# Four graph layers on one chip: the last two layers worked by pairs of items

### Which function is being tuned?

```python
adj_tri = jnp.triu(adj, k=1)
diag_mask = jnp.triu(adj, k=0) - adj_tri
h = hidden_state
for l in range(2):
    m_left = jnp.einsum('bsh,oh->bso', h, W_left[l])
    m_right = jnp.einsum('bsh,oh->bso', h, W_right[l])
    u_left = jnp.einsum('bih,bjh->bij', h, m_left) / sqrt(384)
    u_right = jnp.einsum('bih,bjh->bij', h, m_right) / sqrt(384)
    u = u_left * adj_tri + u_left * diag_mask + u_right * jnp.swapaxes(adj_tri, 1, 2)
    delta = jnp.exp(u) * adj
    attention = delta / (jnp.sum(delta, axis=2, keepdims=True) + 1e-10)
    h_lin = jnp.einsum('bsh,oh->bso', h, W_lin[l]) + b_lin[l]
    ctx = jnp.matmul(attention, h_lin)
    h = jax.nn.relu(_layer_norm(ctx, ln_a[l], ln_b[l]))
x = _layernorm(x + h)
```

### What was edited?

In the last stage two items are worked together in the even steps, both on TensorE and in the masks, exponentials, denominators and scales. The scores of an item are four products of 32 output rows and 96 columns a chunk, in place of two with 64 rows and 128 columns; what is left out belongs to a quarter whose mask is zero. The context of a pair is four 64x64 products. To that end the even items' values and turned deltas stand on the opposite half of the partitions. TensorE's list in the even step is: scores of both, value of one, features, transposes of both deltas, input transpose, contexts of both; in the odd step: features, input transpose, value. The special lists for the end are mostly gone.

```diff
-                    for c in range(C):
-                        for half in halves:
-                            out2 = bank[half, u_bank(n), 0:2 * N].rearrange("p (m j) -> p m j", m=2)
-                            last = nc.tensor.matmul(out2, whole(n)[:, c, half], m_kept[:, us, :, c, j, half],
-                                                    start=(c == 0), stop=(c == C - 1))
-                    last.then_inc(u_ready.sem, 1)
+                    for j in range(2):
+                        at = U_AT + j * P
+                        for c in range(C):
+                            for part, cols in enumerate((slice(0, N + N // 2), slice(N // 2, 2 * N))):
+                                for g in range(2):
+                                    rows = slice(g * N + part * N // 2, g * N + (part + 1) * N // 2)
+                                    both = m_kept[:, us, c, j, g].rearrange("p m n -> p (m n)")
+                                    last = nc.tensor.matmul(bank[rows, PAIR_BANK, at + cols.start:at + cols.stop],
+                                                            whole(first + j)[:, c, rows], both[:, cols],
+                                                            start=(c == 0), stop=(c == C - 1))
+                    last.then_inc(u_ready.sem, 2)
...
-                    last = nc.tensor.matmul(bank[:, rel_ctx_bank(n), 0:D], delta_t[:, b], lin_values[:, b],
-                                            start=True, stop=True)
+                def contexts(first):
+                    pe.wait_ge(*delta_parts_ready.upto(first + 1))
...
+                    for g in range(2):
+                        for j in range(2):
+                            keys = halves[g if j else 1 - g]
+                            last = nc.tensor.matmul(bank[halves[g], PAIR_CTX[j], 0:D], delta_t[keys, j],
+                                                    lin_values[keys, j], start=True, stop=True)
+                    last.then_inc(ctx_ready.sem, 2)
...
                 def body(s, item):
-                    if s > RUN:
-                        return end(s)
-                    n = item(4)
-                    if n is not None:
-                        product(n)
-                    m, first = batch_at(s, item)
-                    if first is not None:
-                        features(first, m, (1, 2) if (first, m) == (2 * RUN, 1) else range(C))
-                    if n is not None:
-                        transpose_delta(n)
+                    first, ended = item(4), s % 2 == 0 and item(4) is not None
+                    m, batch = batch_at(s, item)
+                    if ended:
+                        products(first)
+                    if s % 2 == 0 and item(3) is not None:
+                        lin(item(3))
+                    if batch is not None:
+                        features(batch, m, (1, 2) if (batch, m) == (2 * RUN, 1) else range(C))
+                    if ended:
+                        transpose_deltas(first)
                     if own_input(s, item) is not None:
                         transpose_x(item(0))
-                    if item(3) is not None:
-                        if item(3) % PAIRS == 0:
-                            weights_split(item(3) // PAIRS, 2)
-                        value(item(3), 0, lin_bank(item(3)))
-                    if n is not None:
-                        context(n)
+                    if s % 2 and item(3) is not None:
+                        lin(item(3))
+                    if ended:
+                        contexts(first)
...
+                def pair_exponentials(first):
...
+                    nc.scalar.activation(expo[:, :, 0:N], logits[:, :, 0:N], ACT.Exp, scale=1.0 / TEMPER
+                                         ).then_inc(exp_ready.sem, 2)
+                def take_deltas(first):
...
+                    both = bank[:, PAIR_BANK, TURNED_AT:TURNED_AT + 2 * P].rearrange("p (x n) -> p x n", n=N)
+                    for keys, of in ((halves[0], slice(1, 3)), (halves[1], slice(0, 4, 3))):
+                        done = nc.scalar.activation(delta_t[keys], both[keys, of], ACT.Copy)
+                    done.then_inc(delta_parts_ready.sem, 2)
...
+                def end():
+                    pair_exponentials(LAST - 1)
+                    take_deltas(LAST - 1)
+                    load_roots()
+                    last_context_statistics()
+                    finish(LAST - 3)
+                    finish(LAST - 2)
...
+                    if item(4) is not None:
+                        pair_exponentials(item(4))
+                    if item(3) is not None:
+                        keep_lin(item(3))
+                    if batch is not None:
+                        keep_features(batch, m)
+                    if item(4) is not None:
+                        take_deltas(item(4))
                     if own_input(s, item) is not None:
                         take_hi(item(0))
```

More of the change, by code:

```diff
@@ L108, in four_graph_layers @@
         masked_u = work(2 * P, 2, 2, N)
-        delta_t = work(4 * P, 2, P)
+        delta_t = work(4 * P, 2, N)
         logits = work(6 * P, 2, P)
@@ L334, in ctx_bank @@
         def ctx_bank(n):
[L336 to L348, removed]
+            return 4 if n == 1 else CTX_BANK
         def turned(n):
@@ L386, in context_bank @@
         def context_bank(n):
-            return bank[:, rel_ctx_bank(n), 0:D]
+            return bank[:, PAIR_CTX[n % 2], 0:D]
         def stage_of(n):
@@ L532, in relational @@
             def relational(s, item):
[L533 to L540, removed]
+                if s % 2 == 0 and item(2) is not None:
+                    for n in (item(2), item(2) + 1):
+                        load_edges(n)
+                ended = (LAST - 1, LAST) if s == RUN + LAG[REL] - 1 else (item(7), item(6)) if s % 2 else ()
+                for n in ended:
+                    if n is not None and n // PAIRS == ALL[-1]:
+                        sp.wait_ge(*((last_ready, 1) if n == LAST else fin_ready.upto(n)))
+                        sp.dma_start(out_t[n % PAIRS], normed[:, n % PAIRS]).then_inc(stored, 16)
                 prefetch(2, s)
@@ L627, in context @@
                     pe.wait_ge(*centred.upto(0))
-                elif n == LAST:
-                    pe.wait_ge(*xt_lo_ready.upto(n))
                 elif centred.has(n - 1):
                     pe.wait_ge(*centred.upto(n - 1))
[L632 to L642, removed]
-                    last = nc.tensor.matmul(bank[:, rel_ctx_bank(n), 0:D], delta_t[:, b], lin_values[:, b],
-                                            start=True, stop=True)
+                for g in range(2):
+                    pe.wait_ge(*sides_kept[g].upto(n))
+                for g in range(2):
+                    last = nc.tensor.matmul(bank[halves[g], ctx_bank(n), 0:D], delta2[:, b, halves[g]],
+                                            values[:, b, g * D:(g + 1) * D], start=True, stop=True)
                 last.then_inc(ctx_ready.sem, 1)
@@ L654, in own_product @@
                             own = whole(n)[:, c, halves[g]]
-                            last = nc.tensor.matmul(bank[halves[g], U_BANK[0], 0:N], own, own,
+                            last = nc.tensor.matmul(bank[halves[g], U_BANK, 0:N], own, own,
                                                     start=(c == 0), stop=(c == C - 1))
@@ L862, in end @@
[L862 to L878, removed]
@@ L880, in body, with products @@
[L880 to L890 removed]
+                def products(first):
+                    pe.wait_ge(*m_out[1].upto(first + 1))
+                    if masked_u_ready.has(first - 1):
+                        pe.wait_ge(*masked_u_ready.upto(first - 1))
+                    else:
+                        pe.wait_ge(u_clean, 1)
+                    pe.wait_ge(*xt_plain_ready.upto(first + 1))
+                    us = first // 2 % 2
+                    for j in range(2):
+                        at = U_AT + j * P
+                        for c in range(C):
+                            for part, cols in enumerate((slice(0, N + N // 2), slice(N // 2, 2 * N))):
+                                for g in range(2):
+                                    rows = slice(g * N + part * N // 2, g * N + (part + 1) * N // 2)
[4 more added lines that the diff above has]
+                    last.then_inc(u_ready.sem, 2)
@@ new lines, in transpose_deltas @@
+                def transpose_deltas(first):
+                    pe.wait_ge(*delta_ready.upto(first + 1))
+                    for j in range(2):
+                        at = TURNED_AT + j * P
+                        last = nc.tensor.transpose(bank[:, PAIR_BANK, at:at + P], delta[:, j], ident[:, :])
+                    last.then_inc(delta_t_ready.sem, 2)
+                def contexts(first):
+                    pe.wait_ge(*delta_parts_ready.upto(first + 1))
+                    if first + 1 == LAST:
+                        pe.wait_ge(*lin_kept.upto(first))
```

(189 more changed lines are left out.)

229 lines of the change are left out of this document (94 added, 135 removed).

### What does the profiler show before the change?

How to read it: one execution, slowest core, us unless ns; L and a number is a source line. 1 busy time by engine, 2 the same in 40 slices (tenths; PEclk the granted TensorE clock), 3 DMA queues, 4 the chain that set the end, 5 groups by cost and what they waited for, 6 DMA issues and landing times.

```text
span 371.3 us, 9351 instructions; the slowest of 8 cores (368.5 to 371.3 us)
## 1 busy us (share of the span) xinstructions
PE 354.6 (96%) x3206; PEld 319.1 (86%) x3206; DVE 268.8 (72%) x743; ACT 215.1 (58%) x477; POOL 201.8 (54%) x385
## 2 busy tenths in 40 slices
PE   6899999999999999999999999999999999999980
PEld 3887789898998999999999999999899898898960
DVE  2549689998997978888876785665375674575795
ACT  4655667766664374655466757665565635445354
POOL 7044645547677362444455567677474463556740
PEclk9899999999999999999999999999999999999995
DMA  7890422301202113113121211433211000010012
GB/s 195 183 295 4 117 69 78 120 9 51 69 9 68 28 27 100 28 43 95 27 83 27 91 29 30 108 98 94 60 56 44 10 9 14 9 36 31 31 34 80
DMA packets 21119, 24.04 MB, mean 65 GB/s; under 512 B 11344, under 2 KB 18000, under 8 KB 21072
## 3 DMA queue, kind: packets, MB, share of 16 engines
q1 hardware_dynamic: 21072, 23.44, 22.6%
HBM read 18.62 MB, written 1.57 MB: 54 GB/s over the span
## 4 chain that ended last, share of the span: by engine, by line
PE 89%; DVE 3%; issue 2%; ACT 2%; DMA 2%; POOL 1%; SPq 0%; DVEq 0%; POOLq 0%; ACTq 0%
PE bank L556 63%; PE bank L590 4%; PE bank L787 4%; PE bank L770 4%; PE bank L858 3%; PE bank L639 3%; PE bank L742 3%; PE bank L643 3%; DMA w_raw<-in_weights 2%; PE bank L655 1%; PE bank L616 1%; PE bank L803 1%; POOL attn_work L1820 1%; DVE y_b L1352 0%; DVE bank L1291 0%
## 5 line engine op out<-in xcount | busy, mean ns | idle before, releaser
L556 PE MATMUL bank<-w_hi,xt_hi 128*128 128x384 f32 x240 | 87.1, 363 | 1.9 <-DVE w_lo L1252 1.8
L556 PE MATMUL bank<-xt_hi,w_hi 128*128 128x256 f32 x288 | 83.1, 288 | 0.1
L556 PE MATMUL bank<-w_lo,xt_hi 128*128 128x384 f32 x240 | 81.1, 338 | 0.0
L556 PE MATMUL bank<-w_hi,xt_lo 128*128 128x384 f32 x240 | 81.1, 338 | 0.0
L556 PE MATMUL bank<-xt_lo,w_hi 128*128 128x256 f32 x288 | 79.9, 277 | 0.0
L556 PE MATMUL bank<-xt_hi,w_lo 128*128 128x256 f32 x288 | 79.8, 277 | 0.0
L556 PEld LDWEIGHTS bank<-xt_hi,w_hi 128*128 128x128 f32 x288 | 54.1, 188 | 3.1 <-issue 2.7
L1820 POOL TENSOR_TENSOR attn_work<-attn_work,vec 128x384 f32<-128x384 f32 x32 | 33.0, 1051 | 42.8 <-ACT attn_work L980 42.8
L556 PEld LDWEIGHTS bank<-xt_lo,w_hi 128*128 128x128 f32 x288 | 54.2, 188 | 0.0
L556 PEld LDWEIGHTS bank<-xt_hi,w_lo 128*128 128x128 f32 x288 | 54.1, 188 | 0.0
L556 PEld LDWEIGHTS bank<-w_hi,xt_hi 128*128 128x128 f32 x240 | 45.6, 190 | 5.1 <-issue 1.7
(11 more groups left out here) (165 smaller groups left out, 776.1 us busy)
## 6 DMA issues: line engine op xcount, KB each, us to landing
w_raw<-in_weights SPq DMA_DIRECT2D x18, 576.0 KB, 4.0
v_in<-v_kept_tile SPq DMA_DIRECT2D x64, 49.5 KB, 2.0
vec<-in_vectors SPq DMA_DIRECT2D x6, 288.0 KB, 4.1
normed<-in_x SPq DMA_DIRECT2D x8, 192.0 KB, 6.1
edges<-in_adj SPq DMA_DIRECT2D x48, 32.0 KB, 1.7
out<-normed SPq DMA_DIRECT2D x8, 192.0 KB, 1.9
vec<-in_vectors SPq DMA_DIRECT2D x2, 480.0 KB, 6.2
vec<-in_vectors SPq DMA_DIRECT2D x4, 192.0 KB, 4.9
```

The source lines that it names most:

```text
L556: last = nc.tensor.matmul(outp, l(c), r(c), start=(c == 0 and k == 0), stop=(c == C - 1 and k == 2))
```

### How fast was the old version?

| | before |
|---|---|
| time, median of 3 runs | 371.92 us (371.68 to 408.66) |
| the profiled execution: its span, and the cores' | 371.3 us; 368.5 to 371.3 us |
| TensorE busy | 354.6 us, 96% |
| VectorE, ScalarE, GpSimd busy | 72%, 58%, 54% |
| TensorE's share of the chain that ended last | 89% |
| TensorE's mean granted clock on this core | 0.985 |

### What did the forecast say?

TensorE was taken to bound the last two layers, so changes to its queue reach the end almost one to one. Terms: -5.2 - 0.8 - 2 + 8.5 = +0.5 us, giving 372.4 us, range 367.0 to 377.0.

### What happened to the run time?

The kernel now needs 1.9% more time.

| | before | changed |
|---|---|---|
| time, median | 371.92 us | 379.46 us |
| ratio to before, 95% interval | | 1.0186 (1.0162 to 1.0210) |
| span of the profiled execution, its cores | 371.3 us; 368.5 to 371.3 | 376.8 us; 374.9 to 376.8 |
| TensorE busy | 354.6 us | 351.8 us |

A forecast was written before the change was run, and what follows sets the result against it.

The forecast's parts named there:

- context term: Last stage, TensorE: four 64x64 quadrants replace two full products, 0.65 us a pair instead of 1.30; 5.2 us gained over eight pairs.
- score term: Last stage, TensorE: a quarter fewer columns but 24 instructions an item at 34 ns, still 0.82 us; about 0.8 us gained.
- each pair's contexts wait for the deltas behind ScalarE's feature copy: Even steps: TensorE waits about 1.1 us in seven pairs, 1.4 us with no input transpose left; about 8.5 us lost.
- that nothing else would wait: Forecast sum: its only loss was the delta wait, 8.5 us; no term for VectorE or GpSimd.
- the tail: End: value product covers the feature copy, table load leaves the gap between delta copies, statistics come later; 2 us gained.
- The other side: Strongest objection, faster: 365 us if both its halves hold; faster by over 2% had chance 0.13.
- Its first half: Last stage: the 32-row score products run four abreast, in about 0.6 us an item instead of 0.81.
- its second: Even steps: the wait for the deltas is half of what the forecast thinks.

The follow-up runs named there:

- the kernel without steady waits: Changed kernel with deltas transposed early and taken before the feature copy, VectorE's scores first, and ScalarE's outputs moved behind the feature copy: 371.02 us, 0.9955.

### Why was the prediction wrong?

The forecast was 372.4 us with a range up to 377.0; measured were 379.46, 2.5 us beyond it. In the last stage the change works two items (a pair) in one step. For each pair TensorE makes the scores, VectorE and ScalarE make masked exponentials of them (the deltas), TensorE transposes these, ScalarE copies them, and TensorE makes the contexts.

- **Right: the change gives TensorE less work.** Forecast were 5.2 us from the four 64x64 context products of a pair and 0.8 us from the narrower score products, 6.0 us together. By start times in a steady pair the contexts take 0.81 us instead of 2 x 0.65, and the scores 1.15 us instead of 2 x 0.81: 0.49 and 0.47 us a pair, 3.9 and 3.8 us over eight (a little high for the scores, as the kernel before took those of its last two items in one burst of 1.53 us). With every steady wait taken out, pairs follow at 12.59 us instead of 13.5. The context term was 1.3 us too large and the score term 3.0 us too small, the sum 1.7 us too careful.
- **The mis-sized score term.** 34 ns an instruction was read from 64x64 products with 128 columns and taken for the cost of any quadrant instruction. The 96-column products take 24 ns (1.15 us by 48). With the products put back to 64 rows and 128 columns in the kernel without steady waits, a pair's scores took 1.53 us instead of 1.20 by busy time, and the kernel 372.2 us instead of 371.0. The Trainium skill states a floor ("TensorE: Matmul & The Clock Gate", "Wait — 56ns, not 53.3ns?"): starts of successive matmuls come no closer than about 25 ns, however few the columns. The 24 ns here agree with it to 1 ns.
- **Right: each pair's contexts wait for the deltas behind ScalarE's feature copy.** Forecast about 1.1 us a pair, 8.5 us in all (its own sizes, 1.1 us in seven pairs and 1.4 in one, add up to 9.1); TensorE's slot stays empty for 1.0 us in a steady pair, and the same reading over all eight pairs (0.5 to 1.3 us each, the last one ended by VectorE's value bias) sums to 7.8 us. The copy of the deltas was taken as 0.43 us and is 0.54, as it now covers two items. With the deltas transposed earlier and taken before the features, this wait is gone and the kernel takes 376.0 us, 3.4 us less.
- **Wrong, the step that failed: that nothing else would wait.** The sum had no term for VectorE and GpSimd, that is nothing, without a reason, and booked 2 us of gain in the tail. In the changed order VectorE must scale the pair before, for which it waits on GpSimd's roots, ahead of the new pair's scores and inputs. It read the second pair's scores 4.6 us after they were ready and the last pair's 1.6 us after. TensorE idled 3.6 us for the masks, where it had idled none, and 0.7 us more for inputs that VectorE took late (on a core that kept its clock 1.8).
- **Wrong: the tail.** From the last pair's scores to the end it grew by 1.8 us, one value product discounted, instead of falling by 2. The late mask of the last pair (1.6 us) is part of that. The gain was also read too large: the 0.82 us feature copy and the 1.24 us table load stood in the chain, but TensorE's slots there were empty for only 0.5 and 0.4 us in the kernel before.
- **Wrong by omission: the clock.** After those waits the granted clock fell to 0.50, the 1.2 GHz level, for some 3 us. On the slowest core 5.6 us passed where a core at 2.4 GHz needed 4.0, and the last contexts took 1.56 us instead of 0.88. Not all of that is lost: cores that kept their clock waited 1.3 us or more for VectorE at the next features, the slow one 0.3, so the first place cost about 0.6 us in the end. Half of the cores kept their clock there.
- **The other side.** The strongest objection named was "faster", and no price was put on a slower outcome beyond the range. Its first half came true, 0.58 us an item for the scores where it said about 0.6; its second, half the wait for the deltas, did not. Both pointed at sizes of things already seen; a list order in which an engine waits for another engine's tiny operation was not asked about.

The main cause of the 7.5 us (6.9 by the ratio): the pair order put waits on TensorE, for the deltas and for VectorE's late reading of scores and inputs, that cost more than the 7.7 us of matmul time saved. The two profiled cores add up. From the stage's first scores to the last pair's the changed kernel takes 98.9 us and the kernel before 92.2, and one value product of 1.56 us moved in: 5.1 us lost. By start times the waits there are 6.7 us for deltas, 2.5 for masks and 1.1 for inputs, and the clock took 1.6, against seven pairs' gain of 6.6. The tail adds 1.8, and the stage's first scores start 1.5 us earlier, which makes the 5.5 us between the spans (371.3 and 376.8). What shows the cause is that reordering the lists of TensorE, ScalarE and VectorE, with the same arithmetic and the same products, takes the kernel from 379.5 to 371.0 us, 0.45% below the kernel before (0.9955, 0.9935 to 0.9976). Neither wait explains it alone: taking out the one for the deltas gives 3.4 us, the one for VectorE 0.8 us (within noise), both 5.9 us, and the last 2.6 us came with a third wait, for an output that held up ScalarE's feature copy in layer 5. That third wait of 2.7 us also stood in the kernel with VectorE's list alone reordered and was followed by the lower clock on six cores, which goes with its small gain. More than half of the 7.7 us is lost at the end: from the last pair's scores to the end that kernel needs 19.3 us against 16.9 us before, although one value product of 1.56 us has moved out of it. Whether a special list for VectorE in the last pair would bring those 4 us back was not tried.

### What carries over to other kernels?

When items are batched in a software pipeline, follow for every engine what stands ahead of the newly critical operation in its list, and ask what that waits for: here VectorE came to the scores 4.6 us late, 2.4 us of it in a wait for three small GpSimd operations, 1.9 us together, that stood behind others in GpSimd's list. Waits in such a ring hide each other, so here removing one showed only part of its cost (3.4 and 0.8 us alone, 5.9 together); the price of the set is found by removing all of them. Compare pair-to-pair distances of start times with those of before: they give gains and waits together, where busy time shows the gains alone.

### What did the runs show of the hardware?

- Products of 32 output rows do run side by side: 48 plain float32 score instructions (32 output rows, 96 columns) took 1.15 us, 24 ns each. One full 128x128 context product (two instructions, 384 columns) took 0.65 us, 0.85 ns a column, which would make 81 ns for 96 columns by themselves, an estimate; so some 3.4 ran at once. The eight instructions of four 64x64 context quadrants with 384 columns took 0.81 us. This agrees with what the Trainium skill says under "TensorEngine Tiling (Array Packing)", "Key Properties": different tiles can load and multiply in parallel. With full overlap the quadrants would have taken the 0.65 us of one full product; they reached 0.8 of that.
- Idle of 1.41 and 0.65 us, 0.4 us apart, was followed by the lower clock (0.83 over the next 10 us, 0.50 in its middle) on four cores and not on the other four, with the same instructions at nearly the same times. In the kernel with VectorE's list reordered alone one wait of 2.71 us in layer 5 was followed by it on most cores: over 340 to 350 us six stand at 0.70 to 0.83 and two at 1.00, after the same wait.
